# Column sums in one PSUM bank with more filling work on TensorE, and x of graph 0 loaded after adj

**Profile.** One profiled execution on the slowest core, in us unless ns is written; L12 is line 12 of the kernel. 1 busy time (PEld: TensorE's weight loads), 2 busy tenths in 40 slices (PEclk: granted clock), 3 DMA queues, 4 the chain that ended last, 5 costly groups with the idle time before them and its releaser, 6 DMA issues.

```text
span 289.0 us, 3963 instructions; the slowest of 8 cores (285.8 to 289.0 us)
## 1 busy us (share of the span) xinstructions
PE 277.1 (96%) x1362; PEld 224.7 (78%) x1362; DVE 199.0 (69%) x529; ACT 169.1 (58%) x335; POOL 126.6 (44%) x154
## 2 busy tenths in 40 slices
PE   7599999999999999999999999989999999999996
PEld 6588888888875446788878677778889898888896
DVE  1588898999588998684657566676799766523412
ACT  2476887799847999167248565756844125423330
POOL 1438799889741878717989100050008201000000
PEclk9999999999999999999999999999999999999999
DMA  6999000000150000000040000004000000000002
GB/s 102 316 335 329 24 0 3 0 1 0 41 215 1 0 0 0 3 0 2 0 145 0 0 2 0 0 3 128 0 2 0 0 2 0 0 2 0 0 0 75
DMA packets 4195, 12.53 MB, mean 43 GB/s; under 512 B 592, under 2 KB 2000, under 8 KB 3280
## 3 DMA queue, kind: packets, MB, share of 16 engines
q1 hardware_dynamic: 4032, 12.26, 13.3%
q10 hardware_dynamic: 144, 0.02, 0.1%
HBM read 11.76 MB, written 0.52 MB: 42 GB/s over the span
## 4 chain that ended last, share of the span: by engine, by line
PE 80%; DVE 9%; ACT 6%; issue 3%; DMA 1%; POOL 0%; DVEq 0%; ACTq 0%; POOLq 0%
PE bank L56 19%; PE bank L58 19%; PE bank L57 19%; PE bank L965 7%; PE bank L1370 3%; PE bank L1972 2%; PE bank L497 2%; DMA H<-adj_dram 1%; ACT bank L1413 1%; ACT lstm_gate_g L1413 1%; ACT lstm_tanh L1423 1%; DVE WqT_lo L1801 1%; PE bank L1328 1%; DVE bank L1473 1%; DVE lstm_h L1483 1%
## 5 line engine op out<-in xcount | busy, mean ns | idle before, releaser
L595 ACT ACTIVATE XN<-x_rest,shift,rstd 128x128 f32<-128x128 f32 x56 | 23.1, 487 | 4.4 <-DVE shift L680 4.4
L56 PE MATMUL bank<-AhT_hi,HN_hi 128*128 128x512 f32 x64 | 25.2, 394 | 0.3 <-DVE AhT_lo L714 0.3
L58 PE MATMUL bank<-AhT_hi,HN_lo 128*128 128x512 f32 x64 | 24.9, 390 | 0.0
L57 PE MATMUL bank<-AhT_lo,HN_hi 128*128 128x512 f32 x64 | 24.9, 389 | 0.0
L1029 ACT ACTIVATE Y<-H,bn_shift,bn_scale 128x512 f32<-128x512 f32 x32 | 23.1, 801 | 1.3 <-DVE bn_shift L1086 0.9
L965 PE MATMUL bank<-Y,W2T 128*128 128x512 f32 x48 | 21.5, 594 | 0.1
L626 ACT ACTIVATE H<-bank,vec 128x512 f32<-128x512 f32 x32 | 20.9, 682 | 0.8 <-PE bank L58 0.3
L400 POOL TENSOR_TENSOR HN_lo<-XN,HN_hi 128x512 fp32r<-128x512 f32 (+1 forms) x14 | 17.8, 1270 | 7.1 <-DVE HN_hi L734 7.1
L1413 ACT ACTIVATE bank<-bank,lstm_bias 128x256 f32<-128x256 f32 (+2 forms) x28 | 15.0, 537 | 9.1 <-PE bank L1370 7.7
L727 DVE BATCH_NORM_STATS2 st<-H 128x6 f32<-128x512 f32 x30 | 18.8, 678 | 0.2
L965 PEld LDWEIGHTS bank<-Y,W2T 128*128 128x128 f32 x48 | 9.0, 190 | 10.8 <-issue 7.4
(11 more groups left out here) (351 smaller groups left out, 854.2 us busy)
## 6 DMA issues: line engine op xcount, KB each, us to landing
x_rest<-x_dram SPq DMA_DIRECT2D x3, 1024.0 KB, 12.9
H<-adj_dram SPq DMA_DIRECT2D x4, 256.0 KB, 8.5
AT_raw<-adjT_dram SPq DMA_DIRECT2D x1, 1024.0 KB, 17.4
P_raw<-adj_dram SPq DMA_DIRECT2D x1, 1024.0 KB, 20.0
WihT<-L_WihT_dram SPq DMA_DIRECT2D x1, 1024.0 KB, 5.4
WqT_raw<-adjT_dram SPq DMA_DIRECT2D x1, 1024.0 KB, 4.8
WhhT<-L_WhhT_dram SPq DMA_DIRECT2D x1, 768.0 KB, 6.8
X<-x_dram SPq DMA_DIRECT2D x2, 256.0 KB, 7.3
```

Of the source, the lines that this page charges most:

```text
L56: nc.tensor.matmul(out, w[0], m[0], start=first, stop=False)
L57: nc.tensor.matmul(out, w[0], m[1], start=False, stop=False)
L58: return nc.tensor.matmul(out, w[1], m[0], start=False, stop=last)
L595: last = nc.scalar.activation(XN[s][:, t], xin(2 * q + s)[:, t], ACT.Relu, bias=shift[:, s, t:t + 1], scale=rstd[:, s, t:t + 1])
```

**Starting point.**

| | before |
|---|---|
| median of 3 runs | 291.04 us (290.37 to 291.19) |
| profiled execution | 291.35 us |
| its span, slowest core (7) | 289.0 us |
| spans of the cores | 285.8 (core 6) to 289.0 us |
| transposes start, core 7 / core 6 | 18.26 / 14.99 us |
| TensorE busy, whole span | 277.1 us (96%) |

**Computes.**

```python
h = jnp.maximum(_layernorm(x, axis=-1), 0.0)            # x: 16 graphs x 512 x 128
A_norm = A + jnp.eye(n)                                 # A = adj, 512 x 512
deg = jnp.sum(A_norm, axis=0) + jnp.sum(A_norm, axis=1) - jnp.diagonal(A_norm)
dinv = jax.lax.rsqrt(deg)
A_hat = A_norm * dinv[:, None] * dinv[None, :]
agg = jnp.einsum('nm,bmd->bnd', A_hat, h)
```

**Patch.** Graph 0 of x is loaded after all four adj tiles. The column sums go to one bank and are read by one operation for all degrees; the blocks off the diagonal come first in each tile. The filling products are spread as 12, 12, 3 and 14 instead of 7 and 18. VectorE takes the statistics of graph 0 and their aggregation before row sum 1, and the shift of graph 1 after `dinv`. GpSimd adds the self loops later. ScalarE gets one more small Sigmoid at its start. In the hunks left out, only the index of `root_col` changes further down.

```diff
...
@@ -297,7 +297,7 @@
         s_w1 = sem("l0_w1_done")
         s_h1 = sem("l0_h1_ready")
         s_bnmv = sem("bn_stats_then_mv_ready")
-        WARM = (7, 18)
+        WARM = (12, 12, 3, 14)
         SCALED_BY_DVE = 3
         s_hi = sem("pool_matrix_hi_ready")
         s_ATlo = sem("layer1_matrix_lo_ready")
@@ -332,8 +332,7 @@
 
             for t in range(NT):
                 sp.dma_start(As[:, t], d["adj"][:, t]).then_inc(s_A[t], 16)
-                if t == 0:
-                    load_x(0)
+            load_x(0)
             load_x(1)
             load_x(2)
             sp.dma_start(w1n[:], d["L0_W1T"]).then_inc(s_w, 16)
@@ -374,9 +373,10 @@
                 pool.wait_ge(s_A[t], 16)
                 nc.gpsimd.affine_select(out=A_offdiag[:, t], in_=diagonal_block(t), compare_op=ALU.not_equal, fill=0.0,
                                         base=0, pattern=[[-1, P]], channel_multiplier=1).then_inc(s_off, 1)
-                if t > 0:
-                    self_loops(t - 1)
-            self_loops(NT - 1)
+                if 1 < t < NT - 1:
+                    self_loops(t - 2)
+            for t in range(1, NT):
+                self_loops(t)
             half = slice(0, NT // 2)
             pool.wait_ge(s_xn[0], 1)
             nc.gpsimd.tensor_copy(HN[0][0][:, half], XN[0][:, half]).then_inc(s_half, 1)
@@ -488,18 +488,25 @@
             pe.wait_ge(s_const, 1)
             for _ in range(WARM[0]):
                 nc.tensor.matmul(bank[7][:, 0:P], ones[:], ones[:], start=True, stop=True)
-            for t in range(NT):
+
+            def column_sums(t):
                 pe.wait_ge(s_A[t], 16)
-                pe.wait_ge(s_off, t + 1)
-                for u in range(NT):
-                    rows_t = A_offdiag[:, t] if u == t else As[:, t, u * P:(u + 1) * P]
-
-                    last = nc.tensor.matmul(bank[u][:, 0:P], rows_t, ones[:], start=(t == 0), stop=(t == NT - 1))
-                    if t == NT - 1:
-                        last.then_inc(s_col, 1)
+                for k, u in enumerate([u for u in range(NT) if u != t] + [t]):
+                    if u == t:
+                        pe.wait_ge(s_off, t + 1)
+                    last = nc.tensor.matmul(bank[1][:, u * P:(u + 1) * P], A_offdiag[:, t] if u == t else As[:, t, u * P:(u + 1) * P],
+                                            ones[:], start=(t == 0 and k == 0), stop=(t == NT - 1), skip_group_check=True)
+                return last
+
+            column_sums(0)
             pe.wait_ge(s_const, 4)
             keep_running(WARM[1])
-            pe.wait_ge(s_deg, NT)
+            column_sums(1)
+            keep_running(WARM[2])
+            column_sums(2)
+            column_sums(3).then_inc(s_col, 1)
+            keep_running(WARM[3])
+            pe.wait_ge(s_deg, 1)
             pe.wait_ge(s_rows, NT)
             for u in range(NT):
                 for t in range(NT):
@@ -560,10 +567,11 @@
         def _(act):
             act.dma_start(vec[:], d["vectors"]).then_inc(s_vec, 16)
             act.wait_ge(s_const, 4)
+            nc.scalar.activation(root_col[:, 1:2], eps_col[:], ACT.Sigmoid)
             act.wait_ge(s_vec, 16)
             a = rows["alpha"][0]
             nc.scalar.activation(alpha_half[:], vec[:, a:a + NT], ACT.Sigmoid).then_inc(s_sig, 1)
-            nc.scalar.activation(root_col[:], eps_col[:], ACT.Sqrt)
+            nc.scalar.activation(root_col[:, 0:1], eps_col[:], ACT.Sqrt)
 
             def ln_std(g):
                 act.wait_ge(s_mv, 2 * g + 2)
@@ -573,10 +581,10 @@
             def beside_second_graph(tile):
 
                 if tile == 0:
-                    act.wait_ge(s_deg, NT)
+                    act.wait_ge(s_deg, 1)
                     nc.scalar.activation(dstd[:], deg[:], ACT.Sqrt).then_inc(s_sig, 1)
                 elif tile == 1:
-                    act.wait_ge(s_deg, NT + 1)
+                    act.wait_ge(s_deg, 2)
                     for t in range(SCALED_BY_DVE, NT):
                         act.wait_ge(s_loop, t + 1)
                         nc.scalar.activation(As[:, t], As[:, t], ACT.Identity, scale=dinv[:, t:t + 1]).then_inc(s_rows, 1)
@@ -682,25 +690,24 @@
 
             row_sum(0)
             stats_of(0, 0).then_inc(s_mv, 1)
+            aggregated(0)
             row_sum(1)
-            aggregated(0)
             row_sum(2)
             ln_rstd(0)
             row_sum(3)
             stats_of(0, 1).then_inc(s_mv, 1)
             aggregated(1)
             dve.wait_ge(s_row, NT)
-            for u in range(NT):
-                dve.wait_ge(s_col, u + 1)
-                nc.vector.scalar_tensor_tensor(out=deg[:, u:u + 1], in0=rowsum[:, u:u + 1], scalar=1.0, in1=bank[u][:, 0:1],
-                                               op0=ALU.add, op1=ALU.add).then_inc(s_deg, 1)
+            dve.wait_ge(s_col, 1)
+            nc.vector.scalar_tensor_tensor(out=deg[:], in0=rowsum[:], scalar=1.0, in1=bank[1][:, 0:N:P],
+                                           op0=ALU.add, op1=ALU.add).then_inc(s_deg, 1)
             half = slice(NT // 2, NT)
             dve.wait_ge(s_xn[0], 1)
             nc.vector.tensor_copy(HN[0][0][:, half], XN[0][:, half]).then_inc(s_hn[0], 1)
-            ln_rstd(1)
             dve.wait_ge(s_sig, 2)
             nc.vector.reciprocal(dinv[:], dstd[:]).then_inc(s_deg, 1)
-            dve.wait_ge(s_deg, NT + 1)
+            ln_rstd(1)
+            dve.wait_ge(s_deg, 2)
             for t in range(SCALED_BY_DVE):
                 dve.wait_ge(s_loop, t + 1)
                 nc.vector.tensor_scalar(As[:, t], As[:, t], dinv[:, t:t + 1], None, ALU.mult).then_inc(s_rows, 1)
...
```

More of the change, by code:

```diff
@@ L100, in graph_stack_kernel @@
         eps_col = KEEP.take("eps_col", [P, 1])
-        root_col = KEEP.take("root_col", [P, 1])
+        root_col = KEEP.take("root_col", [P, 2])
         stats = KEEP.take("stats", [P, 2, NT, 6])
@@ L1057, in _ @@
             square_copy(act, 2)
-            nc.scalar.activation(root_col[:], eps_col[:], ACT.Sigmoid)
+            nc.scalar.activation(root_col[:, 0:1], eps_col[:], ACT.Sigmoid)
             for s in range(OWN):
```

**After the run.** The kernel now needs 0.59% more time.

The changed kernel takes 292.76 us, the kernel before 291.04 us, each the median of seven runs: a ratio of 1.0059 with a 95% interval of 1.0042 to 1.0077, so 0.6% slower. One execution of the changed kernel, at 327.35 us, ran with a die at a lower granted clock and is left out of the ratio.

A forecast was written before the change was run, and what follows sets the result against it. The prediction took the kernel to be bound, where the change acts, by the chain ending in the transposes of the scaled adjacency. It summed 291.04 + 0.15 for the chain + 1.3 for the clock = 292.5 us, range 289.7 to 293.7.

The forecast's parts named there:

- The part behind the start of the transposes is fixed at 270.8 us: Behind the start of the scaled adjacency's transposes each core takes the same time, 270.8 us on cores 6 and 7.
- A busier TensorE and one operation for the degrees take away up to 2.4 us of waiting: Degrees' wait for TensorE: one bank, one operation and a busier TensorE would free 2.4 us.
- x lands at 10.8 to 11.6 us, likeliest 11.3, and the transposes start near 18.4 instead of 18.26: Load of graph 0: two loads of 0.76 us behind a tile at 10.10; the gain is spent waiting for x.
- The term for the roots and the shift of graph 1: ScalarE, ahead of the row scaling: two roots and the shift of graph 1 take 0.3 us more than before.
- TensorE idles almost 4 us, then the transposes run at 1.2 GHz, and 1.3 us are lost: TensorE done near 14.5, then idle; the 16 transposes (1.94 us) would double, 1.3 us of it taken as lost.
- The strongest way to the other side: x lands with adj tiles near 10.2, transposes start 1.1 us earlier, TensorE hardly idle: 289.9 us; chance of faster 0.30.
- The sum: Whole kernel: 291.04 + 0.15 for the chain + 1.3 for the clock = 292.5 us; chance of slower 0.50.

**Why the prediction was right, and what in it was mis-sized.**

The main cause: x of graph 0 now lands behind all four adj tiles, and VectorE, which takes its statistics before row sums 1 to 3, stands idle until it is there. With that one load put back the changed kernel took 291.67 us instead of 295.25 us, against 293.14 us for the kernel before on the same chip. Two costs make it up: the transposes don't start earlier, although the degrees no longer wait for the column sums, and TensorE, idle for 5.36 us before them on the slowest core, ran them at 1.2 GHz, which cost 1.4 us. What the rest of the change saves (one bank, more filling work, the order on VectorE and GpSimd) was run only as a whole.

- **"The part behind the start of the transposes is fixed at 270.8 us": right, as long as the clock is full.** After the change, with transposes at 1.2 GHz, that part is 271.4 to 272.9 us on the eight cores of the first chip; with 54 filling transposes in place of 14, and the granted clock at 1.00, it is 270.6 to 270.9 us on the cores of die 1 of the second chip.
- **"A busier TensorE and one operation for the degrees take away up to 2.4 us of waiting": right as a saving, and it was there to be had.** In the changed kernel VectorE no longer waits for the column sums. With x early the kernel was 1.5 us faster than the kernel before (291.67 against 293.14 us, few executions). With x late nothing of it reaches the end, and nothing could: with the late load alone in the kernel before, the degrees on core 6 did not wait for TensorE either.
- **"x lands at 10.8 to 11.6 us, likeliest 11.3, and the transposes start near 18.4 instead of 18.26": right in what holds the start, and in the number partly by luck.** On the slowest core x was used at 10.85, at the early edge of the estimate, but the terms that led there did not hold: the prediction let a late tile of adj land at 10.10 and added 0.76 us for each load behind it. On this core tile 1 was in use at 5.60 and tile 2 at 8.74, and the two loads behind tile 2 took 2.1 us, more than 1 us each. From x to the transposes the prediction had 7.1 us, and 7.18 was measured, on the earliest and the latest core alike; here too two errors cancel. Up to the end of the degrees it took 4.57 us instead of 4.7, and from there to the transposes 2.61 us instead of 2.4. The term for the roots and the shift of graph 1 was 0.3 us over the 2.03 us of the kernel before, and 0.58 us was measured, of which 0.42 us is the shift itself, 0.58 us instead of 0.16; why it took so long stays open. The start came out at 18.03, a gain of 0.2 us where I had a loss of 0.15. The late load alone, on the kernel before, cost 0.35%, about 1.0 us. The Trainium skill ("DMA: Bandwidth & Descriptors", Queues, rings and completion order) says that each DMA engine takes the descriptors of a ring in their order; that fits here, where x was used at 6.3 to 8.0 us as the second load on the first chip and at 8.6 to 10.9 us as the fifth.
- **"TensorE idles almost 4 us, then the transposes run at 1.2 GHz, and 1.3 us are lost": right, the idle time mis-sized.** TensorE had been done at 12.66, not 14.5, and idled 5.36 us on the slowest core, because the last adj tile was in use at 9.41 and the column sums went at 6 passes in 0.83 us and not at 0.24 us each. The transposes took 3.64 us instead of 1.94. The loss itself is what the span behind their start grew by, 290.2 - 18.03 against 289.0 - 18.26: 1.4 us. The kernel with 54 filling transposes was 0.29% over before (interval 0.03 to 0.54%), the changed kernel on the same chip, beside other runs of the kernel before, 0.72%; the difference, 0.43% or 1.3 us, agrees with that cost, loosely.
- **The strongest way to the other side, x landing with the adj tiles near 10.2 us and TensorE hardly idle, did not come about as a whole.** Its first half did: x was used at 10.19, 10.36 and 10.42 us on three cores, and at 8.6 to 9.1 us on four more. But its second half failed: TensorE idled 4.0 to 4.6 us on the three and 2.7 to 3.6 us on the four, the transposes took 3.2 us or more on every core, and the slowest core sets the time.
- **The sum.** Predicted +0.15 for the chain and +1.3 for the clock, 292.5 us; measured -0.2 and +1.4 in the profiled spans, which is 289.0 to 290.2 us, and 292.76 us in the medians. The medians differ by 1.7 us, 0.5 us more than the two profiled spans; a single profiled execution doesn't settle such a remainder.

One of my later expectations failed in part: that the late load alone would also slow the transposes. On the kernel before with only that load moved, they took 1.91 to 1.94 us. There GpSimd adds the self loops of tile 1, which need row sum 1 and so x, before it takes the diagonal out of tile 3; the last column sums and the 18 filling products run late and keep TensorE busy until the transposes start. The slow clock shows there too, but earlier: on the slowest core TensorE idled 4.90 us before those sums, was at 0.50 from 12 to 18 us, and the slow filling held the transposes until 19.02 us. In the changed kernel the sums wait for no row sum behind x, so TensorE is done at 12.66 us and its idle time falls right before the transposes.

**What to carry to other kernels.**

Before a load is moved behind others, look at what the engine that wants it does meanwhile: VectorE takes its list in order, and here one late tile held the row sums behind it for 5.29 us, while the statistics, which used to hide in a wait, then stood at their full length. Follow the hold further: through the row sums it can reach GpSimd and the column sums of TensorE, as it did with the late load alone. Making one engine faster only pays if the other inputs of the join come as early; read from the profile which of them ends last after the change. And filling work has to reach up to the real work: too little let the clock fall here (transposes of 3.64 us), while 30 products with x early delayed the transposes by half a microsecond without a gain in time (291.75 against 291.67 us), and 54 delayed them by 1.5 us on the three cores where x landed first.

**What I had not expected of the hardware.**

- The granted clock can fall after TensorE is at work again. On core 5 of the changed kernel on the second chip, TensorE idled for 4.31 us until 17.93, and yet the windows show 1.00 until 19 and 0.50 behind it, with TensorE busy:

```profile
17.00:19.00 2.00, 1.07 (x10) 1.10 (x11) 1.97 (x8) 2.00 (x6) 0.00 (x0) 1.00 1.06 348
19.00:20.00 1.00, 1.00 (x7) 1.00 (x6) 0.85 (x2) 1.00 (x3) 0.57 (x1) 0.50 0.93 311
20.00:22.00 2.00, 2.00 (x7) 1.52 (x6) 2.00 (x4) 2.00 (x6) 2.00 (x4) 0.50 0.97 299
```

  The transposes took only 2.65 us there, while the first products of the aggregation ran slow instead (0.77 us for the first, 0.47 with the clock at 1.00); the part behind the start of the transposes, 289.7 - 17.93 = 271.8 us, is still 1 us over 270.8. A shorter gap did it too: on core 5 of the first run with x early, TensorE idled 2.31 us until 10.30, the record stayed at 1.00 until 11.5 and was 0.50 from 12 to 15.
- The recorded clock does not always tell the speed. In the kernel before, core 7 is at 1.00 when its column sums pass 8 in 1.91 us; core 2, at 0.50 in its record, has the same 1.92 us for 8. What slowed core 7 the records do not show, and it stays open.
- How much a spread of start-up times is worth: in one profiled execution of the kernel before, the same work reached its transposes between 14.99 us (core 6) and 18.26 us (core 7). Most of it is when the tiles of adj landed (row sum 1 starts at 7.97 and at 10.10 us); part of the rest is that core 6 ran its last 8 passes in 1.06 us and core 7 in 1.91. The slowest core alone makes the time.
